# Second attention: one block of values for all 16 heads, and an output projection that shares a PSUM bank

## The edit

PSUM has eight banks of this size and the phase uses all of them. The values of batch b-1 are made in one block of 32 calls after the first transposes of batch b, into two banks; before, they were made in two blocks into one bank. The second bank is that of the output projection, whose result now goes to `in_ps`, the bank of the turned x and of the query projections. New waits guard this bank: the output projection waits for the queries to be taken out, and the turning of x of a later batch waits for `finish` (`x_ready`). The output projection stands at the end of a step, `finish` one step later than before and behind the step's first `invert`, the second scores block behind the first query projection. The transposed probabilities have eight buffers in place of four. At the end of the first experts' phase ACT waits for the stores of keys and values.

```diff
@@ -591,14 +591,13 @@
         low = [t.sb(f"low{i}", [128, G]) for i in range(2 * U)]
         total = [t.sb(f"total{i}", [128, G]) for i in range(2 * U)]
         inv = [t.sb(f"inv{i}", [128, G]) for i in range(2 * U)]
-        pT = [t.sb(f"pT{i}", [128, G, S]) for i in range(U)]
+        pT = [t.sb(f"pT{i}", [128, G, S]) for i in range(2 * U)]
         centre = t.sb("centre", [128, B])
 
         sc_ps = [[t.ps(f"sc_ps{hf}{r}", [128, G, S]) for r in range(2)] for hf in range(2)]
         t_ps = t.ps("t_ps", [128, G, S])
         in_ps = t.ps("in_ps", [128, G, S])
-        o_ps = t.ps("o_ps", [128, G, S])
-        y_ps = t.ps("y_ps", [128, G, S])
+        o_ps = [t.ps(f"o_ps{hf}", [128, G, S]) for hf in range(2)]
 
         k_in, v_in = [t.sem(f"k_in{i}") for i in range(2)], [t.sem(f"v_in{i}") for i in range(2)]
         norm_own, var_ready, rstd_ready = t.sem("norm_own"), t.sem("var_ready"), t.sem("rstd_ready")
@@ -663,6 +662,8 @@
             def turn_x(b, q):
                 pe.wait_ge(xn_ready, b + 1)
                 pe.wait_ge(q_ready, 2 * b)
+                if not early(b, 4):
+                    pe.wait_ge(x_ready, b - 3)
                 nc.tensor.transpose(in_ps[:, 0, :], xn[q][:, :], k.ident[:, :]).then_inc(xnT_made, 1)
 
             def project_q(b, q, half, bank=in_ps):
@@ -698,24 +699,27 @@
                     mm = nc.tensor.transpose(t_ps[:, c, :], probs[U * q + g][:, c, :], k.ident[:, :])
                 mm.then_inc(pT_made, 1)
 
-            def values(i, b, q, half):
-                pe.wait_ge(pT_ready, U * b + 2 * half + 2)
+            def values(i, b, q):
+                pe.wait_ge(pT_ready, U * b + U)
                 if not early(b, 2):
                     pe.wait_ge(v_in[q], 16 * i)
-                if half or not early(b, 1):
-                    pe.wait_ge(o_ready, 2 * b + half)
-                for c in range(G):
-                    for r in range(2):
-                        at = DH * (HALF * half + 2 * c + r)
-                        mm = nc.tensor.matmul(o_ps[64 * r:64 * r + 64, c, :], v[q][:, at:at + DH], pT[2 * half + r][:, c, :], start=True, stop=True)
-                mm.then_inc(o_made, 1)
+                if not early(b, 1):
+                    pe.wait_ge(o_ready, 2 * b)
+                for half in range(2):
+                    for c in range(G):
+                        for r in range(2):
+                            at = DH * (HALF * half + 2 * c + r)
+                            mm = nc.tensor.matmul(o_ps[half][64 * r:64 * r + 64, c, :], v[q][:, at:at + DH],
+                                                  pT[U * q + 2 * half + r][:, c, :], start=True, stop=True)
+                    mm.then_inc(o_made, 1)
 
             def project_out(b, q):
                 pe.wait_ge(o_ready, 2 * b + 2)
-                if not early(b, 1):
+                pe.wait_ge(q_ready, min(2 * b + 8, 2 * B) if isinstance(b, int) else 2 * b + 8)
+                if isinstance(b, int) and b >= B - 3:
                     pe.wait_ge(x_ready, b)
                 for c in range(NC8):
-                    mm = nc.tensor.matmul(y_ps[:, 0, :], oT[q][:, c, :], k.wo1[:, c, :], start=(c == 0), stop=(c == NC8 - 1))
+                    mm = nc.tensor.matmul(in_ps[:, 0, :], oT[q][:, c, :], k.wo1[:, c, :], start=(c == 0), stop=(c == NC8 - 1))
                 mm.then_inc(y_made, 1)
 
             def step(i, par):
@@ -723,23 +727,22 @@
                 before, ahead = runs(b, -1), runs(b, 2)
                 turn_probs(b, q, 0)
                 if before:
-                    values(i - 1 + par, b - 1, 1 - q, 1)
+                    values(i - 1 + par, b - 1, 1 - q)
                 if ahead:
                     turn_x(b + 2, q)
-                if runs(b, 1):
-                    scores(i + par, b + 1, 1 - q, 1)
                 turn_probs(b, q, 1)
                 if ahead:
                     project_q(b + 2, q, 0)
-                if before:
-                    project_out(b - 1, 1 - q)
+                if runs(b, 1):
+                    scores(i + par, b + 1, 1 - q, 1)
                 turn_probs(b, q, 2)
                 if ahead:
                     project_q(b + 2, q, 1)
-                values(i, b, q, 0)
                 turn_probs(b, q, 3)
                 if ahead:
                     scores(i + 1, b + 2, q, 0)
+                if before:
+                    project_out(b - 1, 1 - q)
 
             pe.wait_ge(k.att1_in, 16 * W1)
             pe.wait_ge(k.kv_taken, 4 * B)
@@ -747,7 +750,7 @@
                 pe.wait_ge(xn_ready, b + 1)
                 nc.tensor.transpose((t_ps if b else in_ps)[:, 0, :], xn[b][:, :], k.ident[:, :]).then_inc(xnT_made, 1)
             pe.wait_ge(xnT_ready, 1)
-            for n, bank in enumerate([o_ps, y_ps, in_ps, t_ps]):
+            for n, bank in enumerate([o_ps[0], o_ps[1], in_ps, t_ps]):
                 b, half = divmod(n, 2)
                 if n == 2:
                     pe.wait_ge(xnT_ready, 2)
@@ -758,7 +761,7 @@
                 if n:
                     scores(0, 0, 0, n - 1) if n < 3 else scores(0, 1, 1, 0)
             rounds(step, pe)
-            values(PAIRS - 1, B - 1, 1, 1)
+            values(PAIRS - 1, B - 1, 1)
             project_out(B - 1, 1)
 
         @block.scalar
@@ -784,13 +787,13 @@
                 act.wait_ge(o_made, 2 * b + half + 1)
                 if not early(b, 2):
                     act.wait_ge(y_made, b - 1)
-                nc.scalar.activation(oT[q][:, G * half:G * half + G, :], o_ps[:, :, :], ACT.Copy).then_inc(o_ready, 1)
-
-            def take_pT(b, g):
+                nc.scalar.activation(oT[q][:, G * half:G * half + G, :], o_ps[half][:, :, :], ACT.Copy).then_inc(o_ready, 1)
+
+            def take_pT(b, q, g):
                 act.wait_ge(pT_made, U * b + g + 1)
-                if not early(b, 1):
-                    act.wait_ge(o_made, 2 * (b - 1) + g // 2 + 1)
-                nc.scalar.activation(pT[g][:, :, :], t_ps[:, :, :], ACT.Copy).then_inc(pT_ready, 1)
+                if not early(b, 2):
+                    act.wait_ge(o_made, 2 * (b - 2) + g // 2 + 1)
+                nc.scalar.activation(pT[U * q + g][:, :, :], t_ps[:, :, :], ACT.Copy).then_inc(pT_ready, 1)
 
             def norm(b, q):
                 if not early(b, 2):
@@ -804,25 +807,26 @@
                 before, ahead, following = runs(b, -1), runs(b, 2), runs(b, 1)
                 if ahead:
                     norm(b + 2, q)
-                take_pT(b, 0)
+                take_pT(b, q, 0)
                 if not early(b, 1):
                     exponentials(b, q, 3)
                 if before:
-                    take_o(b - 1, 1 - q, 1)
+                    take_o(b - 1, 1 - q, 0)
                 if ahead:
                     take_xnT(b + 2, q)
-                take_pT(b, 1)
+                if before:
+                    take_o(b - 1, 1 - q, 1)
+                take_pT(b, q, 1)
                 if ahead:
                     take_q(b + 2, q, 0)
                 if following:
                     exponentials(b + 1, 1 - q, 0)
-                take_pT(b, 2)
+                take_pT(b, q, 2)
                 if following:
                     exponentials(b + 1, 1 - q, 1)
                 if ahead:
                     take_q(b + 2, q, 1)
-                take_o(b, q, 0)
-                take_pT(b, 3)
+                take_pT(b, q, 3)
                 if following:
                     exponentials(b + 1, 1 - q, 2)
 
@@ -831,11 +835,12 @@
                 norm(b, b)
             for b in range(2):
                 take_xnT(b, b, t_ps if b else in_ps)
-            for n, bank in enumerate([o_ps, y_ps, in_ps, t_ps]):
+            for n, bank in enumerate([o_ps[0], o_ps[1], in_ps, t_ps]):
                 take_q(n // 2, n // 2, n % 2, bank)
             for g in range(U):
                 exponentials(0, 0, g)
             rounds(step, act)
+            take_o(B - 1, 1, 0)
             take_o(B - 1, 1, 1)
 
         @block.gpsimd
@@ -901,7 +906,7 @@
                 if early(b, 1):
                     dve.wait_ge(base_ready, GROUPS)
                 dve.wait_ge(y_made, b + 1)
-                nc.vector.scalar_tensor_tensor(out=k.x[:, b, :], in0=y_ps[:, 0, :], scalar=k.tg[:, gate:gate + 1],
+                nc.vector.scalar_tensor_tensor(out=k.x[:, b, :], in0=in_ps[:, 0, :], scalar=k.tg[:, gate:gate + 1],
                                                in1=k.base[:, b, :], op0=ALU.mult, op1=ALU.add).then_inc(x_ready, 1)
 
             def row_stats(b):
@@ -910,22 +915,22 @@
 
             def step(i, par):
                 b, q = 2 * i + par, par
-                before, following = runs(b, -1), runs(b, 1)
+                following = runs(b, 1)
                 if following:
                     find_low(b + 1, 1 - q, 0)
                 invert(b, q, U - 1)
+                if runs(b, -2):
+                    finish(b - 2)
                 if following:
                     find_low(b + 1, 1 - q, 1)
```

(15 more changed lines are left out.)

## What the kernel has to compute

```python
def _L1_xattn_ref(q, k, v, Wq, Wk, Wv, Wo, bo, mask):   # 16 heads of 64
    qh = split_heads(q @ Wq)
    kh = split_heads(k @ Wk)
    vh = split_heads(v @ Wv)
    dots = jnp.einsum('bhid,bhjd->bhij', qh, kh) * SCALE
    ...
    attn = jax.nn.softmax(dots, axis=-1)
    out = jnp.einsum('bhij,bhjd->bhid', attn, vh)
    out = out.transpose(0, 2, 1, 3).reshape(b, n, h * d)
    return out @ Wo + bo
...
    x = x + jnp.tanh(g_xattn[1]) * _L1_xattn_ref(_layernorm(x, axis=-1), ctx_1024, ctx_1024, ...)
```

## Baseline

| what | value |
|---|---|
| median of 3 runs | 652.26 us (648.5 to 656.92) |
| profiled execution | 654.83 us, span 653.0 us |
| PE busy, share of the span | 544.1 us (83%) |
| DVE busy | 362.9 us (56%) |
| ACT busy | 364.9 us (56%) |
| POOL busy | 357.2 us (55%) |

### Profiler output for the unedited kernel

How to read it: one execution, slowest core, us unless ns; L and a number is a source line. 1 busy time by engine, 2 the same in 40 slices (tenths; PEclk the granted TensorE clock), 3 DMA queues, 4 the chain that set the end, 5 groups by cost and what they waited for, 6 DMA issues and landing times. The chain is left out here.

```text
span 653.0 us, 15107 instructions
## 1 busy us (share of the span) xinstructions
PE 544.1 (83%) x4514; PEld 439.4 (67%) x4515; DVE 362.9 (56%) x926; ACT 364.9 (56%) x1138; POOL 357.2 (55%) x361
## 2 busy tenths in 40 slices
PE   1799999997999979999984599999999975205995
PEld 0366666665768759999853478788889865204995
DVE  4387777775373003344231678788888954600553
ACT  1799999992642644343442467666676752302663
POOL 3666666663237713445432698777777852170444
PEclk9999999998899989999986899999999996555998
DMA  3011111164401971222190034545423130022231
GB/s 97 5 58 58 56 56 56 56 202 147 170 13 55 346 267 47 66 66 73 62 362 1 33 114 147 194 134 204 146 96 127 66 123 10 8 105 82 81 97 41
DMA packets 36364, 67.35 MB, mean 103 GB/s; under 512 B 7520, under 2 KB 22880, under 8 KB 34112
## 3 DMA queue, kind: packets, MB, share of 16 engines
q1 hardware_dynamic: 30528, 43.81, 21.6%
q10 hardware_dynamic: 2016, 14.68, 5.7%
q0 software_dynamic: 3776, 8.31, 3.6%
HBM read 43.80 MB, written 28.60 MB: 111 GB/s over the span
## 5 line engine op out<-in xcount | busy, mean ns | idle before, releaser
L439 POOL TENSOR_TENSOR att_probs<-att_probs,att_inv 128x512 f32<-128x512 f32 x64 | 66.5, 1040 | 47.5 <-DVE att_inv L502 47.4
L380 ACT ACTIVATE att_probs<-att_sc_ps,att_low 128x128 f32<-128x128 f32 x256 | 89.9, 382 | 1.6 <-DVE att_low L482 1.2
L855 POOL TENSOR_TENSOR att_probs<-att_probs,att_low 128x512 f32<-128x512 f32 x64 | 66.6, 1040 | 27.5 <-DVE att_low L892 26.0
L1332 POOL DMA_INDIRECT slots<-ffn_rowbuf,ffn_slot x48 | 48.9, 1019 | 55.9 <-ACT ffn_rowbuf L1266 21.3
L860 POOL TENSOR_TENSOR att_probs<-att_probs,att_inv 128x512 f32<-128x512 f32 x64 | 66.5, 1040 | 15.5 <-DVE att_inv L898 15.4
L1198 PE MATMUL ffn_bank<-ffn_xt,ffn_upw 128*128 128x128 f32 x496 | 71.4, 290 | 1.6 <-ACT ffn_xt L1281 1.5
L259 PE MATMUL att_sc_ps<-att_kT,att_qT 128*128 128x512 f32 x128 | 70.4, 638 | 0.6 <-issue 0.6
L1281 ACT ACTIVATE ffn_xt<-ffn_bank 128x128 f32<-128x128 f32 x62 | 17.2, 277 | 92.8 <-PE ffn_bank L1186 92.6
L1208 PE MATMUL ffn_bank<-kept_wdn,ffn_hT 128*128 x496 | 67.3, 279 | 0.5 <-issue 0.3
L1198 PEld LDWEIGHTS ffn_bank<-ffn_xt,ffn_upw 128*128 128x128 f32 x496 | 64.3, 203 | 4.2 <-ACT ffn_xt L1281 2.8
L1340 POOL DMA_INDIRECT outs<-ffn_y,ffn_xin x39 | 37.5, 962 | 53.8 <-DVE ffn_y L1473 51.1
(11 more groups left out here) (178 smaller groups left out, 1183.8 us busy)
## 6 DMA issues: line engine op xcount, KB each, us to landing
kv<-ffn_stage ACTq DMA_DIRECT2D x14, 1024.0 KB, 4.7
kept_kT<-kv SPq DMA_DIRECT2D x14, 512.0 KB, 5.5
kept_v<-kv SPq DMA_DIRECT2D x14, 512.0 KB, 4.3
kept_wup<-in_up SPq DMA_DIRECT2D x16, 256.0 KB, 4.1
kept_wdn<-in_down SPq DMA_DIRECT2D x16, 256.0 KB, 4.7
ffn_xin<-slots SPq DMA_DIRECT2D x23, 128.5 KB, 2.2
ffn_xin<-slots SPq DMA_DIRECT2D x39, 65.0 KB, 2.0
slots<-in_padding SPq DMA_DIRECT2D x8, 260.0 KB, 4.0
```

Source lines behind the costliest of these rows:

```text
L380: last = nc.scalar.activation(p[:, hh, :], src[:, hh, :], ACT.Exp, bias=low[U * q + g][:, hh:hh + 1], scale=-1.0, accum_out=total[U * q + ...
L439: nc.gpsimd.tensor_tensor(p, p, wide(inv[U * q + g][:, :], S), ALU.mult).then_inc(probs_ready, 1)
L855: nc.gpsimd.tensor_tensor(p, p, wide(low[U * q + g][:, :], S), ALU.subtract).then_inc(shifted, 1)
L1332: nc.gpsimd.indirect_dma_start(slots_dram.rearrange("t s c -> (t s) c"), bass.IndirectOffsetOnAxis(slot[p][:, b:b + 1], 0), rowbuf[p][:, b ...
```

## A guess before measuring

PE was taken as fullest, with the new shared-bank loop of 11.6 us setting the step: 10 us over twelve steps plus about 2 at the phase's end, 652 + 12 = 664 us, 8 times in 10 between 651 and 672.

## On the chip

Run time went up by 5.2%.

The changed kernel takes 687.09 us (median of 4 runs, 684.55 to 691.21), the kernel before 654.28 us in the same comparison. The ratio is 1.052, with a 95% interval of 1.043 to 1.061: slower by 5%, outside the range of the prediction.

A forecast was written before the change was run, and what follows sets the result against it.

The forecast's parts named there:

- The change leaves PE's instructions as they are and only moves them: PE in the second attention: the change can win just the small gaps between PE's instructions.
- The strongest way to the other side: Second attention: other engines run far enough ahead, the loop never binds; 12 steps at 9.7 us, about 641 us; no separate chance.
- the pure work of a step: PE's work in a second-attention step without the small gaps, estimated at 9.7 us from starts of back-to-back blocks.
- its step of 10.77 us: Full second-attention step of the kernel before, taken from two profile rows, (472.87 - 451.33) / 2.
- The closed loop over the shared bank: Second attention: x's turn for batch b+2 waits for take-out of b-2's result; loop 11.6 us, 0.85 more than a step.
- 10 us for twelve steps: Second attention: the shared-bank loop's excess of 0.85 us per step, over the twelve steps that have it.
- 2 for the end of the phase: End of second attention: 32 value calls, not 16, and an output projection precede the last projection; about 2 us.
- The wait for the stores at the end of the first experts: ACT's new wait ends before that phase's other work and costs nothing.

## Looking back

### Why the prediction was wrong, and what of it was right

The prediction gave 664 us (651 to 672); the changed kernel took 687.09 us against 654.28 before, 5.2% slower.

**The main cause was left out of the sum: the keys' load.** The change puts the output projection behind the last scores of each step. These scores need keys whose load stands in SyncE's program behind the load of the values, which waits for a block of values to end, and, while the second experts' weights are loaded, behind three more loads. The keys were issued at 470.75 us and the scores could not begin before 477.00, though PE was ready at 474.4. Before, the same load went out at 461.82 us and the scores began at 467.54, with 1.8 us of projection and a block of 16 value calls (1.0 us) ahead of them; in that step PE did not wait for them, and from 384 to 500 us it waited at the scores for 3.3 us in all, against 17.5 in the changed kernel. With the keys' load queued ahead of the values' load, the changed kernel took 664.02 us: 23 of the 33 us. With only the new order put into the kernel before (the projection behind the last scores, the take-out of the result a step later), no bank shared, it took 676.28 us, 22 us more than before; about 3 us of that came in steps without a wait for keys. With the projection put back ahead of the scores, it took 668.99 us; with the keys queued ahead of the weights only, 668.56 us.

**"The change leaves PE's instructions as they are and only moves them" was the step that failed.** It is true of their number, and it was read as if a moved piece could only close gaps. The prediction put the price of moving them at nothing. But a piece that moves also stops covering a load: the prediction followed the signals of the engines and never asked, for the scores that lost 1.8 us of projection and 1.0 us of values ahead of them, when their keys land. That price was 19.1 us of the phase (223.2 us, and 204.1 with the keys queued early). The strongest way to the other side that it named, PE at 9.7 us a step, did not come either: steps were 13.6 us, later 11.4. And 9.7 us was too low as the pure work of a step: PE full, a step took 10.3 us, in the kernel before once the weights were loaded (483.24 to 493.50) as in the changed kernel with the keys queued early and the result taken out first. Between the two rows that gave the prediction its step of 10.77 us, PE had stood at the scores for 0.76 us once.

**The closed loop over the shared bank was right, in mechanism and size.** The prediction's one cost was this loop: the projection's result now lies in the bank of the turned x and the queries, so the turn of x waits for the take-out of the result, which stands behind a row minimum and an inversion in DVE's order; the loop was put at 11.6 us. Steps free of the wait for keys took 11.4 us in the changed kernel and 11.45 us in the kernel with the keys queued early. With the take-out moved to the front of DVE's step as well, the time fell from 664.02 to 651.89 us. Against the kernel before, as the prediction reckoned it (10 us for twelve steps and 2 for the end of the phase), the kernel with the keys queued early shows this: its twelve steps from the first projection on took 136.5 us (386.73 to 523.23) against 127.1 (386.96 to 514.02), 9.4 us more, and the rest of the phase 67.6 us against 65.8, 1.8 us more. That the edit of the take-out was worth 12 us too is chance, since the edit brings the step down to 10.3 us and not to the 10.77 from which the prediction counted. That the kernel with only this loss took just the 664 us forecast for the whole change does not make that forecast right: two thirds of the loss were not in it.

**The wait for the stores at the end of the first experts cost nothing, as forecast.** From the start of ACT's last copy to the first statistics of the next phase it was 2.82 us before (345.78 to 348.60) and 2.90 us after (347.56 to 350.46).

**The rest of the change is neutral to within a few us.** With the keys queued early and the result taken out first, the changed kernel took 651.89 us, 0.998 of the kernel before (0.994 to 1.001). So the block of 32 value calls, the second bank and the eight buffers of probabilities, with the two edits, come to nothing that can be measured in sum (the two edits alone on the kernel before were not tried): in the kernel before, PE was already busy for 72.01 of 73 us (457 to 530 us). In the changed kernel itself the block of values lies in the loop over the keys, with 2.00 us for 32 calls against 1.09 for 16 before; what that adds was not measured by a run of its own.

### What to carry to other kernels

When work moves on the fullest engine, list for each moved piece the loads that it needs, and where they stand in the program of the queue that issues them: a load behind another one's wait goes out only when that wait ends, so its landing moves with an engine's work. Put such a load at the place where its own buffer comes free, ahead of loads that wait longer and of loads that nobody needs yet; that one edit was worth 23 us here. Before a bank is shared by two users, walk the path from the release of one to the next use of the other through every engine's fixed order, and compare its length with the step; where it is longer, the first thing to try is the place of the releasing instruction in its engine's order, after the loads are right: then it was worth 12 us here, and before they were it cost 6 us.

### What the runs showed of the hardware that was not expected

A wait of TensorE of a few microseconds can cost more than itself. In the changed kernel with the result taken out of the bank as the first thing of DVE's step, PE stood for 3.32 us before the scores; in the 6 us from 455 to 461 us the granted clock was 0.51, the level of 1.2 GHz, and the next projection took 3.78 us where it takes 2.05 at 1.00. That projection lay in the loop that caused the wait: its steps took up to 17.0 us, against 13.6 in the changed kernel and 13.2 in the one step here (487.32 to 500.54) in which the clock stayed at 1.00. So removing another wait of 10 us in all made the kernel slower, 692.74 against 687.09 us. In the changed kernel the same happened once in the middle of the phase: scores of 2.08 us and a granted clock of 0.69 from 448.5 to 454 us behind a wait of 2.25 us, while the other waits there from 400 us on, of 1.8 to 2.6 us, left the clock at 1.00. One of 3.26 us, at the end of that loop in the kernel with the result taken out first, left it at 1.00 as well. So the clock did not fall after every such wait. The Trainium skill says of this gate, in its page "TensorE: Matmul & The Clock Gate", Part 1, that "the default state is throttled, and activity releases the throttle"; the trace agrees, with 0.51 behind the wait and 1.00 again from 461 us on.

In the changed kernel a load of 512 KB of keys took 5.7 us from issue to landing (median of six, 400 to 480 us) while weights were loaded too, and 4.8 us (median of four, 500 to 545 us) when they were not; the first is over half of a step of 10.3 us. The four loads that stood ahead of the keys, that of the values among them, took 1.92 us of SyncE's time by their issue alone.
